# Attention scores as 32-row tiled products of four heads, and another order of work in the head of a two-layer kernel

## The chip, the cores and the metric

The kernel runs on all 8 cores of one Trainium2 chip. Every core works on its own 4 of the 32 sequences and shares nothing with the others. The time of a run is that of the slowest core, in microseconds on the device. An engine's name stands as the profile has it: PE is TensorE (PEld its loads of the stationary operand), DVE is VectorE, ACT is ScalarE, POOL is GpSimd, SP is the engine from whose queue most transfers are issued.

## The reference

Two layers, one after the other, over `x` of 32 sequences x 128 positions x 512 features; 16 heads of 32 features.

```
xn = layernorm(x); q, k, v = xn @ Wq + bq, xn @ Wk + bk, xn @ Wv + bv
# layer 0 (linear attention): k masked, q softmax over features, k softmax over positions
attn = einsum('bhse,bhsd->bhed', k, v);  y = einsum('bhtd,bhed->bhte', q, attn)
# layer 1 (full attention), per sequence and head
att = softmax(q @ k.T + (1 - mask) * -1e6);  y = att @ v
# both layers end alike
scale, shift = split(silu(cond) @ emb_W + emb_b)
h = layernorm(y) * (1 + scale) + shift;  x = x + silu(h) @ out_W + out_b
```

## The kernel before

A core's 4 sequences are two pairs. A unit is a pair in a layer, so there are four units u: 0 and 1 are the two pairs in layer 0, 2 and 3 the same pairs in layer 1. Everything is written out by hand: for each engine the program is one list of steps, and semaphores alone tie the lists together. A step that is listed early and waits holds up all that is listed behind it on its engine. In the names a digit in brackets is the pair or unit, then the sequence s of the pair, or a chunk of 128 features (c, 4 of them) or a half of the chunks.

The weights come as 32 pieces of 512 KB through a ring of four buffers (`raw`). SP issues the load of piece i when piece i-4 has been used up: a weight piece when its low part is formed, an embedding piece when its product is done. ACT rounds a piece to `w_hi` (`upper`), then POOL (`lower`) or DVE (`lower_weight`) forms the rest `w_lo`; a projection is w_hi x hi + w_lo x hi + w_hi x lo, each a product of type fp32r, 256 or 512 columns at a time. In layer 0 DVE takes three of the pieces and POOL the others.

The head of the program is the way to the first products: x lands, `x_stats(0)`, POOL's `root(0)`, `x_norm(0)`, `turn_x(0)` on PE, `x_scale(0)`, `x_parts(0)`, then `k0(0, .)` (keys of pair 0) and `q0(0, .)` (queries), which need `w_lo` and the rows of biases that `rows_parts` forms. Meanwhile POOL clears buffers (`clear_wide`), and `offsets()` multiplies two rows of one partition each.

The attention of layer 1, per pair: `k1` and `q1` give keys and queries with features in the partitions, four heads of 32 features in each chunk of 128. To get the scores of a single head out of a product over all 128 partitions, the other operand is `k_wide` or `q_wide`, cleared to zero, into which SP spreads the four heads by DMA (`spread_k`, `spread_q`), each at its own 128 of 512 columns. `rough(p, n)` forms scores with the query as rows (one product of 512 columns for the mask, one for q times k_wide), n being 4 s + c; `maxima(p, n)` reduces them on DVE to the negative maximum of each row; `turn_max(p)` transposes these, `split_shift(p)` splits them in two parts of bf16. `scores(p, n)` then makes the scores the other way round: three fp32r products of 512 columns, and four bf16 products of 128 columns that add the shift. `expose(p, n)` on ACT takes the exponential, and `times_v(p, n)` multiplies it by the values, in four products. In the list of PE, times_v(n - 2) stands behind scores(n), so that two chunks are in work while a third is scored; four banks (`chunk_bank`) go round.

`keep_warm` are products that nobody reads. The last unit's `y_read_out(3, s, part)` on DVE takes half of a sequence (two chunks) at a time.

Of the kernel before, what the change touches and what calls it, by code (L numbers as in the profile page):

```python
# [27 lines left out]
P = 128  # L28
B, T, D, E = 32, 128, 512, 1024
H, DH = 16, 32  # L30
C = D // P
# [32 lines left out]
ON_VECTOR = [PLACE["w", 0, KW, 0], PLACE["w", 0, QW, 0], PLACE["w", 0, QW, 1]]  # L64
# [12 lines left out]
def pair(u):  # L77
    return u % PAIRS
# [20 lines left out]
def build():  # L99
# [10 lines left out]
    mask_row_dram = dram("mask_row", [1, SEQS * T], I32)  # L110
    wide_dram = dram("wide", [4, D])
    out_dram = dram("out", [PAIRS, T, 2, D], kind="ExternalOutput")

    with ExitStack() as ctx:
# [21 lines left out]
        pick_q = sb("pick_q", [P, P], F32R)  # L136
        pick_off = sb("pick_off", [P, P], F32R)
        ident = sb("ident", [P, P])
# [24 lines left out]
        shift_q = sb("shift_q", [P, 2 * H])  # L163
        shift_rows = sb("shift_rows", [P, P], BF16)
        pick = sb("pick", [P, 2 * H], BF16)
        idle = sb("idle", [P, 1])
        k_wide = sb("k_wide", [P, C, 2, HC, T], F32R)


# [15 lines left out]
        prob = sb("prob", [P, 4, HC, T])  # L185
        v1 = sb("v1", [P, 2, H + WIDE - 1, V1])


        with ExitStack() as c:
            rows_raw = sb("rows_raw", [P, 2, D], c=c)  # L190
            rows_hi = sb("rows_hi", [P, 2, D], F32R, c=c)
            mask_row = sb("mask_row_sb", [P, SEQS * T], I32, c=c)
            ones = sb("ones", [P, P], c=c)
        q_wide = sb("q_wide", [P, 2, C, 2, HC, T], F32R)
# [32 lines left out]
        max_bank = bank_b[0:2 * H, 0, 0:P]  # L227
# [8 lines left out]
        def chunks_of(u, part):  # L236
# [4 lines left out]
        x_in = [sem(f"x_in{p}") for p in range(PAIRS)]  # L241
        ring_in = [sem(f"ring_in{r}") for r in range(RING)]
        (cols_in, rows_in, mask_cols_in, mask_row_in, wide_in, k_spread_in, q_spread_in, stored) = [
            sem(n) for n in "cols_in rows_in mask_cols_in mask_row_in wide_in k_spread_in q_spread_in stored".split()]

        (zeroed, ident_done, ones_done, consts_done, attn_cleared, rows_cleared, rows_step, offsets_formed, rows_done, mask_rows_done, valid_done,
         counted, cond_tanh_done, cond_done, off_done, pick_done, picks_cleared, wide_cleared, v_cleared, chain) = [
            sem(n) for n in (
                "zeroed ident_done ones_done consts_done attn_cleared rows_cleared rows_step offsets_formed rows_done mask_rows_done valid_done "
                "counted cond_tanh_done cond_done off_done pick_done picks_cleared wide_cleared v_cleared chain").split()]  # L250
# [57 lines left out]
        def _(sp):  # L308
# [5 lines left out]
            def spread_k(p):  # L314

                if p == 0:
                    sp.wait_ge(wide_cleared, 1)
                sp.wait_ge(khi_done, C * (p + 1))
                for j in range(HC):
                    part = slice(DH * j, DH * j + DH)  # L320
                    sp.dma_start(k_wide[part, :, :, j, :].bitcast(F32).rearrange("p c s t -> p (c s) t"),
                                 kT[part, 0].bitcast(F32).rearrange("p c s t -> p (c s) t")).then_inc(k_spread_in, 16)

            def spread_q(p):
                if p == 0:
# [12 lines left out]
            sp.dma_start(res[:, 0], x_dram[0]).then_inc(x_in[0], 16)  # L338
# [9 lines left out]
            all_embedding = PLACE["e", 1, EC - 1] + 1  # L348
            for i in range(RING, all_embedding - RING):
                load(i)  # L350
            spread_k(0)
            for i in range(all_embedding - RING, all_embedding):
                load(i)
            spread_q(0)
            for i in range(all_embedding, len(PIECES)):
                load(i)
            spread_k(1)
            spread_q(1)
# [5 lines left out]
        def _(pool):  # L364
# [41 lines left out]
            def clear_wide(tensor):  # L406
                nc.gpsimd.memset(tensor.bitcast(F32), 0.0).then_inc(wide_cleared, 1)

# [18 lines left out]
            nc.gpsimd.memset(pick_off[:].bitcast(F32), 0.0).then_inc(picks_cleared, 1)  # L427
            pool.wait_ge(consts_done, 2)
            root(0)

            lower(0, KW, 1)
# [5 lines left out]
            clear_wide(k_wide[:])  # L437
            clear_wide(q_wide[:, 1, 0:2])
            clear_wide(q_wide[:, 1, 2:4])
# [16 lines left out]
            lower(1, QW, 0)  # L456
            root(2)
            lower(1, QW, 1)

            pool.wait_ge(rows_done, 2)  # L460
            pool.wait_ge(mask_rows_done, 1)
            pool.wait_ge(counted, 1)
            lower(1, VW, 0)
            lower(1, VW, 1)
            clear_wide(q_wide[:, 0, 0:2])

            pool.wait_ge(y_done, 2 * PAIRS)
            nc.gpsimd.memset(v1[:], 1.0).then_inc(v_cleared, 1)
# [1031 lines left out]
```

## Time and profile before

| what | value |
|---|---|
| runs | 203.15 us median of 3 (202.46 to 203.90) |
| span of the profiled execution, slowest core (2) | 201.1 us |
| spans of all cores | 196.7 to 201.1 us |
| granted TensorE clock, mean of core 2 | 0.975 |

The span runs from the first to the last instruction of that core; the median of the runs stands 2.05 us above it, and that difference is taken as lying around the span. PE is the busiest engine. A matmul's busy time overlaps that of the next one, so durations of single matmuls are longer than the distance between their starts; the views in order of time give both.

### The profile page before, as it was taken

To read this page: it belongs to the slowest core of one execution; us is meant where nothing else is said; L and a number is where in the kernel's file an instruction comes from. 1 tells how busy PE (TensorE), PEld (TensorE's weight loads), DVE (VectorE), ACT (ScalarE), POOL (GpSimd) and SP (SyncE) were. 2 spreads that over 40 slices of the span, in tenths; PEclk is the share of its full clock that TensorE was granted. 3 is DMA by queue.
4 is the path that set the end of the run, shared out by engine and by line. 5 is a ranking of instruction groups with operands and counts; after the bars stand their busy time and mean duration, and the time that the engine had idled before them with its cause. 6 is when DMAs were issued, how large, how long until landed. Compare 5 with 4: busy or idle time off the path is not lost.

```text
span 201.1 us, 3529 instructions; the slowest of 8 cores (196.7 to 201.1 us)
## 1 busy us (share of the span) xinstructions
PE 176.5 (88%) x1128; PEld 145.8 (72%) x1128; DVE 141.8 (71%) x280; ACT 64.5 (32%) x104; POOL 74.6 (37%) x73
## 2 busy tenths in 40 slices
PE   6647809999997888869989799999999999999993
PEld 6647707766896666768949467678999787788971
DVE  4489998896598999877795539842657897223771
ACT  0292141116425137364124100355322410334440
POOL 2259775490091823919890201104614020201100
PEclk9996976999999999999999999999999999999999
DMA  4999056326884060231458995000005093100002
GB/s 98 284 318 337 23 183 236 108 100 209 259 259 114 7 205 1 68 140 46 166 108 226 256 195 161 0 3 0 0 3 104 11 173 83 52 3 0 0 0 104
DMA packets 12331, 23.35 MB, mean 116 GB/s; under 512 B 1173, under 2 KB 7317, under 8 KB 12186
## 3 DMA queue, kind: packets, MB, share of 16 engines
q1 hardware_dynamic: 12024, 23.09, 40.4%
q8 instruction: 9, 0.15, 0.3%
q10 hardware_dynamic: 290, 0.05, 0.2%
q14 instruction: 8, 0.07, 0.1%
HBM read 18.94 MB, written 1.05 MB: 99 GB/s over the span
## 4 chain that ended last, share of the span: by engine, by line
PE 57%; DVE 24%; issue 8%; DMA 6%; POOL 1%; ACT 1%; DVEq 1%; SPq 0%; POOLq 0%; ACTq 0%
PE bank_y L839 4%; PE bank_y L953 4%; DMA raw<-stream 4%; PE bank_t L953 4%; PE bank_t L860 4%; DVE rows_raw L1295 3%; PE bank_a L928 3%; PE bank_a L736 3%; PE bank_a L715 3%; PE bank_b L928 3%; PE bank_b L715 3%; DMA res<-x 3%; DVE yz L1216 2%; DVE xt L1079 2%; PE bank_b L736 2%
## 5 line engine op out<-in xcount | busy, mean ns | idle before, releaser
L402 POOL TENSOR_TENSOR w_lo<-raw,w_hi 128x1024 fp32r<-128x1024 f32 x13 | 32.0, 2477 | 27.5 <-ACT w_hi L497 27.5
L736 PE MATMUL bank_a<-xT_hi,w_hi 128*128 128x256 f32 x64 | 17.2, 300 | 2.8 <-DVE xT_hi L1095 2.8
L497 ACT CAST w_hi<-raw 128x1024 fp32r<-128x1024 f32 x16 | 16.1, 1043 | 7.7 <-PE bank_a L757 4.7
L412 POOL TENSOR_TENSOR v<-v,cols_sb 128x512 f32<-128x512 f32 x4 | 4.5, 1117 | 33.9 <-DVE v L1148 33.9
L736 PE MATMUL bank_a<-xT_hi,w_lo 128*128 128x256 f32 x64 | 16.8, 293 | 0.0
L736 PEld LDWEIGHTS bank_a<-xT_hi,w_hi 128*128 128x128 f32 x64 | 12.7, 199 | 3.1 <-issue 3.1
L692 PE MATMUL bank_a<-ident 128*128 128x128 f32 x80 | 11.9, 318 | 1.9 <-POOL ident L421 1.9
L692 PEld LDWEIGHTS bank_a<-ident 128*128 128x128 f32 x80 | 11.5, 233 | 1.9 <-issue 1.9
L736 PEld LDWEIGHTS bank_a<-xT_hi,w_lo 128*128 128x128 f32 x64 | 12.8, 200 | 0.0
L1216 DVE TENSOR_SCALAR yz<-yz,y_moments,y_rstd 128x512 f32<-128x512 f32 x8 | 10.0, 1248 | 3.6 <-POOL y_rstd L379 3.6
L715 PE MATMUL bank_b<-w_hi,xT_hi 128*128 128x512 f32 x16 | 7.5, 470 | 5.5 <-DVE bias_rows L1302 5.5
L376 POOL TENSOR_TENSOR y_rstd<-y_moments,eps 128x1 f32<-128x1 f32 x8 | 1.9, 239 | 25.6 <-DVE y_moments L1212 25.6
L741 PE MATMUL bank_a<-xT_lo,w_hi 128*128 128x256 f32 x64 | 11.0, 296 | 0.0
L591 ACT ACTIVATE prob<-bank_a,score_off 128x512 f32<-128x512 f32 x8 | 5.5, 688 | 15.9 <-PE bank_a L932 15.7
L1226 DVE TENSOR_SCALAR yz<-bank_y,film 128x128 f32<-128x128 f32 x28 | 9.5, 399 | 1.1 <-PE bank_y L825 1.1
L1201 DVE RECIPROCAL y_sum<-bank_y 128x16 f32<-128x16 f32 (+1 forms) x5 | 1.2, 233 | 12.6 <-PE bank_y L953 12.6
L715 PE MATMUL bank_a<-w_hi,xT_hi 128*128 128x512 f32 x24 | 9.7, 403 | 0.0
L388 POOL TENSOR_TENSOR res<-res,wide_rows 128x1024 f32<-128x1024 f32 x4 | 9.7, 2429 | 0.0
L741 PEld LDWEIGHTS bank_a<-xT_lo,w_hi 128*128 128x128 f32 x64 | 9.4, 203 | 0.3 <-issue 0.2
L860 PE MATMUL bank_t<-raw,cond_pad 128*32 128x512 f32 x64 | 8.3, 603 | 1.3 <-DMA raw<-stream 1.3
L715 PE MATMUL bank_a<-w_lo,xT_hi 128*128 128x512 f32 x24 | 9.4, 392 | 0.0
L715 PEld LDWEIGHTS bank_b<-w_hi,xT_hi 128*128 128x128 f32 x16 | 3.5, 221 | 7.1 <-issue 6.5
(189 smaller groups left out, 477.9 us busy)
## 6 DMA issues: line engine op xcount, KB each, us to landing
raw<-stream SPq DMA_DIRECT2D x32, 512.0 KB, 5.4
q_wide<-qT SPq DMA_DIRECT2D x8, 256.0 KB, 6.5
res<-x SPq DMA_DIRECT2D x2, 512.0 KB, 8.5
wide_rows<-wide SPq DMA_DIRECT2D x1, 1024.0 KB, 14.2
k_wide<-kT SPq DMA_DIRECT2D x8, 128.0 KB, 2.8
out<-res SPq DMA_DIRECT2D x4, 256.0 KB, 2.1
cols_sb<-cols ACTq DMA_DIRECT2D x1, 46.0 KB, 8.7
mask_cols_sb<-mask_cols ACTq DMA_DIRECT2D x1, 2.0 KB, 5.7
```

The costliest lines, as they stand in the source:

```text
L388: nc.gpsimd.tensor_tensor(out=res[:, pair(u)], in0=res[:, pair(u)], in1=wide[:, n:n + 1, :].broadcast_to([P, 2, D]), op=ALU.add).then_inc( ...
L402: nc.gpsimd.tensor_tensor(out=w_lo[:, m, 2 * h:2 * h + 2].rearrange("p c d -> p (c d)"), in0=raw[:, slot_of(i)], in1=w_hi[:, m, 2 * h:2 * ...
L497: nc.scalar.copy(w_hi[:, m, 2 * h:2 * h + 2].rearrange("p c d -> p (c d)"), raw[:, slot_of(i)]).then_inc(w_upper, 1)
L692: nc.tensor.matmul(bank_a[:, 1, 0:P], ident[:], ident[:], start=True, stop=True)
L715: nc.tensor.matmul(out, lhs_hi(c, s), w[:, m, c, :], start=(c == 0 and w is w_hi), stop=False)
L736: nc.tensor.matmul(out, w[:, m, c, f * P:(f + 1) * P], xT_hi[:, c].rearrange("p s t -> p (s t)"), start=(c == 0 and w is w_hi), stop=False)
L741: last = nc.tensor.matmul(out, w_hi[:, m, c, f * P:(f + 1) * P], xT_lo[:, c].rearrange("p s t -> p (s t)"), start=False, stop=(stop and c ...
L860: last = nc.tensor.matmul(bank_t[tile * DH:(tile + 1) * DH, 0], cond_pad[:, k + j, :], raw[:, slot_of(pieces[j]), h * D:(h + 1) * D], star ...
L928: nc.tensor.matmul(bank, kT[:, ks, c, s, :], q_wide[:, qs, c, s].rearrange("p h t -> p (h t)"), start=(k == 0), stop=False)
L953: last = nc.tensor.matmul(bank[:, c // 2, k * V1:(k + WIDE) * V1], prob[:, n % 4, h, :], v1[:, s, c * HC + h:c * HC + h + WIDE, :].rearran ...
L1216: nc.vector.tensor_scalar(yz[:, s], yz[:, s], y_moments[:, s, 0:1], y_rstd[:, s:s + 1], ALU.subtract, ALU.mult).then_inc(y_normed, 1)
L1226: last = nc.vector.tensor_scalar(z[:, s, c], z_bank(u, s, c), film[:, layer(u), 0, c, n:n + 1], film[:, layer(u), 1, c, n:n + 1], ALU.mult ...
```

## The change

- `rough` and `scores` take each head by itself: 32 partitions of the stationary operand against the same 32 of the moving one, 128 columns, head j of every chunk into bank j. A call covers all four chunks of a sequence: `rough(p, s)` is 4 products of 512 columns and 16 of 128, `scores(p, s)` is 48 fp32r products and 16 bf16 ones of 128 columns. Neighbours in the list always differ in j, so in partitions and in bank.
- `k_wide`, `q_wide`, their clears on POOL and the 16 spreading DMAs are gone. The mask's offsets come as a broadcast load (`off_raw`) and are split on DVE (`offset_rows`); small selection tables are made there too (`picks_by_quad`). The maxima are copied to a second half (`max_copied`), and `split_shift` covers 128 partitions instead of 32.
- One signal stands for 64 products, where before it was one for 7: exponentials start when all four banks of a sequence are scored. `times_v(p, s, j)` takes head j of all four chunks, and the y of a sequence is complete only with the last of them. `scores(p, 1)` waits for the exponentials of `scores(p, 0)`, and stands behind the whole of times_v(p, 0, .).
- In the head: x of pair 0 comes in two halves; ACT does a tanh of one column before all else; DVE takes `lower_weight(KW, 1)` from POOL, and both `rows_parts` stand before the query weights; `offsets()` is gone; in `by_columns` the products with w_lo come last and wait for it by themselves; the clears of `attn` and `v1` stand before `root(0)`; `silu_of_condition` stands before `k_shift(0, 0)`.
- In layer 1, `v_rows(2, 1)` moves ahead of the second `rough`, `turn_x(3)` and `v_rows(3, 1)` ahead of `turn_max`, and `turn_y(3, 0)` behind all of `times_v`.

```diff
-ON_VECTOR = [PLACE["w", 0, KW, 0], PLACE["w", 0, QW, 0], PLACE["w", 0, QW, 1]]
+ON_VECTOR = [PLACE["w", 0, m, h] for m in (KW, QW) for h in range(2)]
...
+            sp.dma_start(res[:, 0, 0], x_dram[0][:, 0]).then_inc(x_in[0], 16)
+            sp.dma_start(res[:, 0, 1], x_dram[0][:, 1]).then_inc(x_second_in, 16)
...
-            spread_k(0)
...
+            sp.dma_start(off_raw[:], mask_off_dram.broadcast_to([P, SEQS * T])).then_inc(off_in, 16)
...
+            nc.gpsimd.memset(v1[:], 1.0).then_inc(v_cleared, 1)
+            pool.wait_ge(consts_done, 2)
+            root(0)
             lower(0, VW, 0)
...
+            nc.scalar.activation(warm_act[:], eps[:, 0:1], ACT.Tanh)
             upper(0, KW, 0)
...
+            def rough(p, s):
...
+                    pe.wait_ge(max_done, 8 * p + 4)
                 t0 = (2 * p + s) * T
+                for j in range(HC):
+                    nc.tensor.matmul(chunk_bank[j], pick_off[head(j), :],
+                                     off_rows[head(j), t0:t0 + T].unsqueeze(1).broadcast_to([DH, C, T]),
+                                     start=True, stop=False)
+                for c in range(C):
+                    for j in range(HC):
+                        last = nc.tensor.matmul(chunk_bank[j][:, c * T:(c + 1) * T], qT[head(j), 0, c, s, :], kT[head(j), 0, c, s, :],
+                                                start=False, stop=(c == C - 1))
+                last.then_inc(rough_done, 1)
...
+            def scores(p, s):
+
+                if s == 0:
                     pe.wait_ge(shift_split, p + 1)
+                    pe.wait_ge(pick_done, 1)
+                else:
+                    pe.wait_ge(exp_done, 8 * p + 4)
+                for c in range(C):
+                    for k, (ks, qs) in enumerate(((0, 0), (0, 1), (1, 0))):
+                        for j in range(HC):
+                            nc.tensor.matmul(chunk_bank[j][:, c * T:(c + 1) * T], kT[head(j), ks, c, s, :], qT[head(j), qs, c, s, :],
+                                             start=(k == 0), stop=False)
...
+            rough(0, 0)
             turn_embedding(1)
...
             v_rows(2, 1)
+            rough(0, 1)
+            turn_x(3)
             turn_max(0)
...
+            scores(0, 0)
+            for j in range(HC):
+                times_v(0, 0, j)
+            scores(0, 1)
             k1(1, 0)
...
+            for j in range(HC):
+                times_v(0, 1, j)
...
+                if s == 1:
+                    dve.wait_ge(max_done, 8 * (p + 1))
+                    nc.vector.tensor_copy(shift_q[:, :, 2 * C:4 * C], shift_q[:, :, 0:2 * C]).then_inc(max_copied, 1)
...
-                    dve.wait_ge(pv_done, 8 * pair(u) + 4 * s + 2 * at.stop)
+                    dve.wait_ge(pv_done, 8 * pair(u) + 4 * s + 4)
...
+            def offset_rows():
+
+                dve.wait_ge(off_in, 16)
+                link(nc.vector.tensor_scalar(off_raw[:], off_raw[:], 1.0, SCORE_OFF, ALU.subtract, ALU.mult))
+                link(nc.vector.tensor_copy(off_hi[:], off_raw[:]))
+                nc.vector.scalar_tensor_tensor(out=off_rows[:], in0=off_hi[:].bitcast(F32), scalar=off_is_lo[:], in1=off_raw[:],
+                                               op0=ALU.mult, op1=ALU.add).then_inc(off_rows_done, 1)
...
+            lower_weight(KW, 1)
             rows_parts(1)
-            offsets()
+            rows_parts(0)
             lower_weight(QW, 0)
             lower_weight(QW, 1)
-            rows_parts(0)
+            silu_of_condition()
             k_shift(0, 0)
```

PE in layer 1, pair 0, from the maxima's products to the first scores. `bank_a` and `bank_b` are the four banks in pairs. Before:

```order
L908 MATMUL bank_b<-bias_rows,pick_off 128x512 [waits k_spread_in,qlo_done,qhi_done]
L910 MATMUL bank_b<-k_wide,qT 128x512
...
L868 MATMUL bank_t<-ident,xt 128x128 [waits emb_copied]
...
L908 MATMUL bank_b<-bias_rows,pick_off 128x512 [waits max_done]
...
L916 MATMUL bank_b<-ident,shift_q 32x128 [waits max_done]
...
L928 MATMUL bank_a<-q_wide,kT 128x512 [waits shift_split,q_spread_in,pick_done]
L928 MATMUL bank_a<-q_wide,kT 128x512 x2
L932 MATMUL bank_a<-shift_rows,pick 128x128 x4
```

The same place in the changed kernel:

```order
L873 MATMUL bank_b<-off_rows,pick_off 128x512 x2
L878 MATMUL bank_a<-kT,qT 128x128 x2
L878 MATMUL bank_b<-kT,qT 128x128 x2
...
L835 MATMUL bank_t<-ident,xt 128x128 [waits emb_copied]
...
L678 MATMUL bank_t<-w_hi,xT_hi 128x512 [waits klo_done,emb_read]
...
L873 MATMUL bank_a<-off_rows,pick_off 128x512 [waits max_done]
...
L885 MATMUL bank_b<-ident,shift_q 128x128 [waits max_copied]
L897 MATMUL bank_a<-qT,kT 128x128 [waits shift_split,pick_done]
L897 MATMUL bank_a<-qT,kT 128x128
L897 MATMUL bank_b<-qT,kT 128x128 x2
```

The value rows (L678, before at L715) moved in between the two halves of the maxima's products, and there they wait for `emb_read`, which DVE gives between its own two halves.

DVE in the head, from the low parts of x to the first maximum of the keys. Before:

```order
L1100 TENSOR_TENSOR xT_lo<-xt,xT_hi 128x512 [waits xhi_v]
L1302 SCALAR_TENSOR_TENSOR bias_rows<-rows_hi,row_is_lo,rows_raw 128x512 [waits rows_step,zeroed]
L1295 TENSOR_SCALAR rows_raw<-rows_raw 1x512 [waits rows_in]
L1295 TENSOR_SCALAR rows_raw<-rows_raw 1x512
L1106 TENSOR_TENSOR w_lo<-raw,w_hi 128x1024 [waits w_upper] x2
L1302 SCALAR_TENSOR_TENSOR bias_rows<-rows_hi,row_is_lo,rows_raw 128x512 [waits rows_step,zeroed]
L1113 TENSOR_REDUCE k_max<-bank_a 128x4 [waits k_done]
```

The same place in the changed kernel:

```order
L1065 TENSOR_TENSOR xT_lo<-xt,xT_hi 128x512 [waits xhi_v]
L1071 TENSOR_TENSOR w_lo<-raw,w_hi 128x1024 [waits w_upper]
L1286 SCALAR_TENSOR_TENSOR bias_rows<-rows_hi,row_is_lo,rows_raw 128x512 [waits rows_step,zeroed] x2
L1071 TENSOR_TENSOR w_lo<-raw,w_hi 128x1024 [waits w_upper] x2
L1277 SCALAR_TENSOR_TENSOR cond_t<-cond_t,cols_sb 128x32 [waits cond_tanh_done,zeroed]
L1279 TENSOR_SCALAR cond_pad<-cond_t 128x8x4 [waits chain]
L1078 TENSOR_REDUCE k_max<-bank_a 128x4 [waits k_done]
```

The two rows_raw steps are gone, a weight's low part and the two small steps for the condition came in, and the bias rows are ahead of the query weights.

## Rows read from the trace of the kernel before

**Rows 1.** The page: busy time and share of each engine.

```profile
PE 176.5 (88%) x1128; PEld 145.8 (72%) x1128; DVE 141.8 (71%) x280; ACT 64.5 (32%) x104; POOL 74.6 (37%) x73
```

**Rows 2.** The page: chain that ended last, by engine.

```profile
PE 57%; DVE 24%; issue 8%; DMA 6%; POOL 1%; ACT 1%; DVEq 1%; SPq 0%; POOLq 0%; ACTq 0%
```

**Rows 3.** Waits of PE: for whom, us in total, times, longest.

```profile
PE bank_b L715 <- DVE bias_rows L1302: 5.5, 1, 5.5
...
PE bank_t L860 <- DMA raw<-stream: 1.3, 1, 1.3
```

**Rows 4.** POOL in order of time, head: start, us, what, [idle before].

```profile
12.41 2.45 POOL L402 TENSOR_TENSOR w_lo<-raw,w_hi 128x1024 fp32r<-128x1024 f32 x1 [2.67 <-ACT w_hi L497]
...
16.70 3.52 POOL L407 MEMSET k_wide<- 128x4096 f32 x1
20.14 3.56 POOL L407 MEMSET q_wide<- 128x2048 f32 x2
26.36 5.45 POOL L402 TENSOR_TENSOR w_lo<-raw,w_hi 128x1024 fp32r<-128x1024 f32 x2 [2.65 <-ACT w_hi L497]
```

**Rows 5.** DVE in order of time, head.

```profile
13.65 2.40 DVE L1095 CAST xT_hi<-xt 128x512 fp32r<-128x512 f32 x1
...
17.94 6.50 DVE L1295 TENSOR_SCALAR rows_raw<-rows_raw 1x512 f32<-1x512 f32 x2
24.47 2.36 DVE L1106 TENSOR_TENSOR w_lo<-raw,w_hi 128x1024 fp32r<-128x1024 f32 x2
26.75 2.83 DVE L1302 SCALAR_TENSOR_TENSOR bias_rows<-rows_hi,row_is_lo,rows_raw 128x512 fp32r<-128x512 f32 x1
...
48.17 0.43 DVE L1095 CAST xT_hi<-xt 128x512 fp32r<-128x512 f32 x1
```

**Rows 6.** ACT in order of time: the table load, and the first exponential.

```profile
8.97 1.28 ACT L497 ACT_TABLE_LOAD   x1 [8.97 <-DMA raw<-stream]
...
130.67 0.69 ACT L591 ACTIVATE prob<-bank_a,score_off 128x512 f32<-128x512 f32 x1
```

**Rows 7.** PE in order of time: head, behind an L860, near the end.

```profile
16.20 0.36 PE L736 MATMUL bank_a<-xT_hi,w_hi 128*128 128x256 f32 x1 [2.80 <-DVE xT_hi L1095]
...
19.24 0.41 PE L736 MATMUL bank_a<-xT_hi,w_lo 128*128 128x256 f32 x1
19.46 0.41 PE L736 MATMUL bank_a<-xT_hi,w_hi 128*128 128x256 f32 x1
...
113.57 0.50 PE L839 MATMUL bank_y<-w_hi,u_hi 128*128 128x512 f32 x1
113.91 0.40 PE L839 MATMUL bank_y<-w_lo,u_hi 128*128 128x512 f32 x1
...
187.70 3.76 PE L692 MATMUL bank_a<-ident 128*128 128x128 f32 x32
```

**Rows 8.** Busy time by stretch: us, then PE, PEld, DVE, ACT, POOL; PEclk, DMA.

```profile
30.00:52.00 22.00, 22.00 (x119) 15.10 (x119) 16.88 (x32) 6.93 (x11) 9.46 (x7) 0.91 0.49 156
```

**Rows 9.** The chain in order of time: start, us on the chain, what.

```profile
103.64 1.04 PE bank_t L860 x8
...
130.57 0.76 PE bank_a L928 x3
131.34 0.24 PE bank_a L932 x4
...
132.56 0.92 PE bank_y L953 x8
...
144.34 0.96 PE bank_a L736 x8
```

**Rows 10.** One line's instructions: ns min/median/max, first and last start.

```profile
L860 PE MATMUL bank_t<-raw,cond_pad x64: 589/592/617, 34.9 to 119.8; 128*32 128x512 f32 x64
```

**Rows 11.** DVE in order of time: maxima of pair 0; the last y.

```profile
121.87 1.26 DVE L1178 TENSOR_REDUCE shift_q<-bank_b 128x4 f32<-128x512 f32 x2
...
188.86 0.43 DVE L1208 BATCH_NORM_STATS2 y_stats<-yz 128x6 f32<-128x256 f32 x1
```

More of the change, by code:

```diff
@@ L661, in _ @@
             x_upper(3)
[L662 to L667 removed]
+            for j in range(HC):
+                expose(0, 0, j)
+            upper(1, OW, 0)
+            upper(1, OW, 1)
+            for j in range(HC):
+                expose(0, 1, j)
             k_upper(1, 0)
@@ L676, in _ @@
             u_upper(2, 1)
-            for n in range(2 * C):
-                expose(1, n)
+            for s in range(2):
+                for j in range(HC):
+                    expose(1, s, j)
             for s in range(2):
@@ L1037, in _ @@
             v_rows(3, 0)
-            for n in range(C):
-                rough(1, n)
+            rough(1, 0)
             out_rows(2, 0)
-            for n in range(C, 2 * C):
-                rough(1, n)
+            rough(1, 1)
             out_rows(2, 1)
+            v_rows(3, 1)
             turn_max(1)
-            v_rows(3, 1)
-            for n in range(2 * C):
-                scores(1, n)
-                if n >= 2:
-                    times_v(1, n - 2)
+            scores(1, 0)
+            for j in range(HC):
+                times_v(1, 0, j)
+            scores(1, 1)
+            for j in range(HC):
+                times_v(1, 1, j)
             turn_y(3, 0)
-            times_v(1, 2 * C - 2)
-            times_v(1, 2 * C - 1)
             keep_warm(WARM_TAIL)
@@ L1399, in _ @@
             x_stats(3)
-            for n in range(C):
-                maxima(0, n)
+            maxima(0, 0)
             read_embedding(1)
             x_norm(3)
-            for n in range(C, 2 * C):
-                maxima(0, n)
-            dve.wait_ge(pick_done, 2)
+            v_read_out(2, 1)
+            maxima(0, 1)
             split_shift(0)
-            v_read_out(2, 1)
             x_scale(3)
@@ L1427, in _ @@
             u_lower(2, 1)
-            for n in range(2 * C):
-                maxima(1, n)
+            maxima(1, 0)
             out_add(2, 0)
+            maxima(1, 1)
+            out_add(2, 1)
+            v_read_out(3, 1)
             split_shift(1)
-            v_read_out(3, 1)
-            out_add(2, 1)
             y_read_out(3, 0, 0)
```

263 lines of the change are left out of this document (103 added, 160 removed).

## The prediction

> **What bounds the kernel now.** First the busy shares: PE 88%, with DVE at 71% behind it [rows 1]. Then the chain that ended last: over half of it is PE, a quarter DVE [rows 2], so work taken from PE counts, if DVE doesn't then end last. Third the waits of PE: by far the longest, 5.5 us, is for the row of biases in the head [rows 3]. The stretch from 30 to 52 us behind it has PE busy throughout [rows 8].
>
> Why that wait is there is read from DVE and POOL side by side. DVE's one-partition step L1295 took 6.50 us for two instructions while POOL cleared k_wide and q_wide from 16.70 to 23.70 [rows 4, 5]. The rounding of x (L1095) took 2.40 us under POOL's L402 and what follows it, and 0.43 us later with POOL idle; the bias row at 26.75 took 2.83 us under another L402 [rows 4, 5]. DVE's subtraction L1106 took its usual 1.2 us each. So some steps of DVE that read and write only SBUF stand still until POOL's instruction is over, and others don't.
>
> All sums are on the profiled span of 201.1 us; the median run is 2.05 us more, and I add that unchanged: a saving in the span is taken off 203.15.
>
> **The head.** The table load (1.28 us, [rows 6]) goes under the wait for the first piece; x in halves lets the first statistics go ahead, worth one of them, 0.65 us. With POOL idle the rounding of x takes 0.43 instead of 2.40 us. Together: k0 starts at about 16.2 - 0.65 - 1.97 = 13.6, less 0.3 that the earlier rounding of the first piece gives, 13.3 us. It then waits for the low part of the second key piece, now on DVE: the rest of x's low parts to 14.5, that piece (1.2 us) to 15.7, bias rows (an estimate of 0.7 us each: 512 columns, as a maximum of 0.6 [rows 11]) to 16.5 and 17.2. The three blocks of 13 products that remain of k0 took 5.7 us before, between 39 x 0.12 and 39 x 0.213: the latter distance is that of the 1.2 GHz level, the former of 2.4 GHz [rows 7, 9]. I leave 5.7 and have k0 end at 22.2. DVE forms the query pieces from 17.2 to 19.6 (2.36 us, [rows 5]), so q0 needn't wait: it starts at 22.2, not 29.73. That is 7.5 us. The stretch behind it had a mean clock of 0.91 [rows 8], so 4 of 22 us at the low level and 2 us lost, right behind the wait. Behind it PE is full, but DVE is nearly so: it has from the first k_shift to the second value row 17.4 us of work and waits, gets about 2 us of `offset_rows` on top, and its two small steps for the condition may now stand under a POOL L402. Walking both lists, DVE is ready for turn_q's condition at 39.3 and PE at 39.0, against 48.8 before. I take **8.5 us** for the head; 7 if the small steps stall as L1295 did, 9.6 if nothing does.
>
> The clears on POOL cost nothing otherwise, except before the y of pair 1: behind POOL's y_root(1, 1) stands now the 2.5 us bias_res(2) in place of a 1.8 us clear, and DVE's y_norm waits for it: **+0.5**. The spread DMAs were hardly waited for: the 1.3 us for a piece [rows 3] follows from the ring, whose load is issued when embed(1, 0) is done in both kernels; I leave it.
>
> **The new products.** Nothing in the trace splits the 128 rows. Bounds: one after another, an fp32r product costs 0.12 us (its distance at 256 columns, [rows 9]) and a bf16 one 0.06 (0.24 for four), plain float32 0.23 (0.92 for four in two instructions each). The nearest row for products side by side is the embedding's: four products, 32 columns of the array each, as eight instructions of 0.592 us each, take 1.04 us together [rows 9, 10]. An instruction of plain float32 on 128 columns takes 0.117 us (L692, 32 in 3.76, [rows 7]), so on 512 some 0.45, and eight one after another would be 3.6. So four groups do run together there. I take four row groups as one product: a quad of fp32r costs 0.12, of bf16 0.06. Going over to another tiling costs 0.1 us: behind L860 the distance is 0.34 instead of 0.23 [rows 7]. Then S, one call of scores, is 12 x 0.12 + 4 x 0.06 + 0.2 = 1.9 us, against four chunks of 0.76 + 0.24 = 4.0 before [rows 9]. R, one call of rough, is 0.23 + 4 x 0.12 + 0.2 = 0.9, against 4 x 0.46 = 1.85. Bounds for a quad: 0.06 below, 0.48 (no overlap) above.
>
> The Trainium skill ("TensorE: Matmul & The Clock Gate", Part 3) gives a measured gain of 3.07 for four 32-row products of 512 columns, not 4. By it a quad would be 0.16 us, S 2.4 and the sum below 2 us worse, 199.8.
>
> **What the order gives back.** Walked on the clock of the profile.
> Pair 0: DVE ends x_stats(3) at 121.96, then four maxima of 0.6 each ([rows 11]: two in 1.26, overlapping) to 124.4 and the embedding to 124.7. Only then may v_rows(2, 1) start on PE: 127.5; second rough 128.4; four maxima 130.9; copy 0.2, turn_max 0.3, the two split steps 0.6 and their hops: scores at 132.3 instead of 129.4, **+2.9**. So the R saved isn't gained; DVE ends last. Each sequence then is S + 0.85 (first exponential, 0.69 [rows 6], and hops, PE idle) + 3.68 (four heads by the values, as 0.92 [rows 9]; narrower products don't help if loads of weights set the pace). Before, a pair was 8 x (1.0 + 0.92) = 15.5 with the idle bits. Now 2 x 6.4 = 12.9, k1(1, 0) between as before: k1(1, 1) starts at 148.1 instead of 147.54. **Pair 0: +0.6.**
> Pair 1: rough(1, 1) waits for DVE's maxima to 165.9, the copy stands at 169.8, but split_shift is listed behind v_read_out(3, 1), which wants the value rows at 172.45: scores at 174.0 instead of 172.4. Two sequences: 186.9. There turn_y(3, 0) comes only now; z_form(3, 0) on DVE wants it and is listed ahead of y_read_out(3, 1, .), whose two halves (1.17 each, the last ending at 189.29 before, [rows 11]) both stand behind the last product. Walk: 187.4, 188.1, 190.4, aggregate and POOL's root 191.8, y_norm 192.45, turn_y(3, 1) at 192.6 instead of 191.49. keep_warm (3.76 us, [rows 7]) used to fill all of this; now PE idles 1.7 us behind it. **Pair 1 and tail: +1.1.**
>
> New idle stretches of about 3 us stand ahead of v_rows(2, 1) and of scores(0, 0). After 2.8 us idle [rows 7] PE soon fell to 1.2 GHz for 3.4 us in the head, which costs half of what is run there, 1.5 us; after shorter waits it didn't fall. I put **+1.0** for two such chances.
>
> Sum: -8.5 + 0.5 + 0.6 + 1.1 + 1.0 = -5.3: span 195.8, time 203.15 - 5.3 = **197.8 us**. A quad's price enters 4 S and two exposed R: 56 quads. At 0.06 that is 3.4 us less, with the best head 193.3; at 0.215 the whole gain is gone.
>
> **Rivals.**
> 1. *Short fp32r products are no cheaper than plain float32*, 0.23 us a quad although four run together. For: every fp32r product of before has 256 columns or more, and all of 128 or fewer are plain. Against: in these rows the time follows the columns. 56 x 0.11 = 6.1 more: 203.9, no change.
> 2. *Row groups don't overlap*, slower. The rows of overlap split columns, where each product loads 32 columns of weights; here each loads 128, sixteen loads where one was. S = 48 x 0.12 + 16 x 0.06 + 0.2 = 6.9, R = 0.92 + 1.92 + 0.2 = 3.0: 4 x 5.0 + 2 x 2.1 = 24 more: 222. It decides from a quad of 0.215, which is a factor of overlap below 2.2. This is also the case in which the change doesn't do what it says. The skill's same page (LDWEIGHTS) says that a load of 32 rows takes as long as one of 128; with loads one by one it is this rival. The overlap of the loads in the trace is shown only for 32 columns.
> 3. *DVE sets the head*: offset_rows, the condition's steps and the masks stall under POOL one after another, or pieces land late; the head gives 4.5 instead of 8.5: 201.8.
>
> **Chances.** Forecast 0.55, rival 1 0.2, rival 2 0.1, rival 3 0.15. The runs of the kernel spread by 0.7%, so 1% is about what a measurement can tell. Faster by over 1% (under 201.1): most of the forecast, and a third of rival 3 and of rival 1's lower side, 0.62; within 1%: 0.2; slower: rival 2 and rival 1's upper side, 0.18. The range leaves out rival 2 and the best corners: 192 to 205.
>
> **What the new profile would show.** No wait for bias_rows, q0's first product near 22; DVE's copies of the maxima and the idle of PE ahead of scores(0, 0), 3 us; in scores, four products starting within 0.03 us and the next four 0.12 behind (0.23: rival 1; 0.48: rival 2); about 0.8 us of PE idle behind each scores; turn_y(3, 1) 5.7 us behind the last times_v. The forecast is wrong if the head doesn't start q0 before 25, or if a call of scores takes over 2.7 us.

## The result, and the profile after

The changed kernel takes **221.32 us** (median of 4 runs, 220.81 to 221.72) against 203.19 us for the kernel before (202.46 to 203.9): ratio 1.088, 95% interval [1.084, 1.093]. The forecast was 197.8 with a range of 192 to 205. In some executions the cores of one die are longer at a lower granted clock; ratios with an interval go by the other executions alone, and of e9 below there is only one such. The time lies near the 222 us of rival 2 (row groups that don't overlap), but that is a coincidence: the row groups do overlap, and the time went elsewhere.

The page of after, in the order in which before was read: span, busy shares, PE and the granted clock in 40 slices of 5.5 us, and the chain that ended last (compare [rows 1, 2]).

```profile
span 220.2 us, 3864 instructions; the slowest of 8 cores (206.7 to 220.2 us)
PE 186.6 (85%) x1320; PEld 159.8 (73%) x1320; DVE 137.4 (62%) x286; ACT 63.4 (29%) x105; POOL 60.8 (28%) x67
PE   6959898899798955978996856979997895989994
PEclk9988999999999979996999585557999998555599
PE 47%; DVE 26%; issue 10%; DMA 8%; POOL 3%; ACT 3%; DVEq 1%; SPq 0%; POOLq 0%; ACTq 0%
```

PE is busy 10 us longer than before although it has less to do. The reason stands under it: in two stretches the clock row shows 5 instead of 9, which is the 1.2 GHz level. Busy time by stretch says the same (columns: stretch, us, then PE, PEld, DVE, ACT, POOL, the granted clock, DMA share, GB/s):

```profile
125.00:133.00 8.00, 4.87 (x39) 3.35 (x37) 4.38 (x10) 1.64 (x3) 1.04 (x1) 0.71 0.01 2
133.00:144.00 11.00, 10.06 (x96) 9.90 (x96) 2.84 (x10) 4.30 (x6) 2.35 (x1) 0.50 0.01 1
144.00:151.50 7.50, 6.34 (x78) 6.12 (x79) 4.32 (x6) 2.42 (x4) 3.05 (x3) 0.50 0.00 0
151.50:165.00 13.50, 13.50 (x118) 13.46 (x117) 6.31 (x15) 2.52 (x6) 3.10 (x3) 1.00 0.00 1
185.00:209.00 24.00, 22.11 (x162) 21.78 (x159) 5.74 (x20) 6.37 (x12) 0.74 (x2) 0.51 0.01 1
```

On this core (6) the low level lasts from 131.0 to 151.5 and from 185.6 to 209.5 us, with 6.8 us more from 120.8. Before, in the profiled core, it was low in the head, at 17 to 20 and 27 to 34 us, and not again until 201. All eight cores show the first long stretch after, and six of them the second.

PE in order of time: the first call of rough at 2.4 GHz, then scores(0, 0) and its value products at 1.2 GHz.

```profile
117.75 0.23 PE L878 MATMUL bank_a<-kT,qT 32*128 32x128 f32 x2
117.76 0.22 PE L878 MATMUL bank_b<-kT,qT 32*128 32x128 f32 x2
117.81 0.28 PE L878 MATMUL bank_a<-kT,qT 32*128 32x128 f32 x2
117.92 0.28 PE L878 MATMUL bank_a<-kT,qT 32*128 32x128 f32 x2
118.03 0.28 PE L878 MATMUL bank_a<-kT,qT 32*128 32x128 f32 x2
...
132.87 0.48 PE L897 MATMUL bank_a<-qT,kT 32*128 32x128 f32 x2 [1.11 <-DVE shift_rows L1158]
133.12 0.45 PE L897 MATMUL bank_a<-qT,kT 32*128 32x128 f32 x2
133.33 0.45 PE L897 MATMUL bank_a<-qT,kT 32*128 32x128 f32 x2
...
137.17 7.01 PE L922 MATMUL bank_y<-v,prob 128*128 128x99 f32 x32 [0.94 <-ACT prob L554]
```

Two products into bank_a and two into bank_b start within 0.01 us of each other, and from 117.81 on the next four follow every 0.11 us: the row groups run together, at the price that was forecast (0.12). At the low level the distance is 0.21. The 32 value products take 7.01 us; eight of them took 0.92 before, 3.68 for 32 [rows 9].

Waits of PE that are new against [rows 3], where that for bias_rows stood; it is gone:

```profile
PE bank_a L897 <- DVE shift_rows L1158: 2.9, 2, 1.7
PE bank_t L678 <- DVE emb L1248: 2.8, 1, 2.8
PE bank_a L705 <- DVE xT_lo L1065: 2.8, 2, 2.3
PE bank_b L885 <- DVE shift_q L1151: 2.0, 1, 2.0
PE bank_y L922 <- ACT prob L554: 1.9, 2, 0.9
PE bank_a L700 <- ACT prob L554: 1.2, 1, 1.2
```

Last the head: q0's first product starts at 22.45 with no wait. DVE and POOL in order of time show what happens to that lead at x_parts(2):

```profile
22.45 0.39 PE L678 MATMUL bank_b<-w_hi,xT_hi 128*128 128x512 f32 x1
...
83.56 0.69 DVE L1062 TENSOR_TENSOR xT_lo<-xt,xT_hi 128x512 fp32r<-128x512 f32 x1
84.06 5.19 POOL L381 TENSOR_TENSOR w_lo<-raw,w_hi 128x1024 fp32r<-128x1024 f32 x2 [4.89 <-ACT w_hi L461]
84.16 2.85 DVE L1065 TENSOR_TENSOR xT_lo<-xt,xT_hi 128x512 fp32r<-128x512 f32 x1
87.15 0.59 PE L705 MATMUL bank_a<-xT_lo,w_hi 128*128 128x256 f32 x3 [2.25 <-DVE xT_lo L1065]
```

The same kind of step (L1062) took 0.69 us a moment earlier, and this one 0.69 us in before (at 90.56, with POOL's step starting 0.3 us behind it). Here POOL starts 0.1 us ahead and DVE's step ends about when POOL's first of two does.

### The profile page after: what moved, and what is told of

It is laid out like the page before. It is cut to its first block, busy times and chain, and to the rows that moved or that the text cites. A ratio compares the mean times of both kernels' runs of the same rounds, so it can differ in the third digit from the quotient of the medians.

```text
span 220.2 us, 3864 instructions; the slowest of 8 cores (206.7 to 220.2 us)
## 1 busy us (share of the span) xinstructions
PE 186.6 (85%) x1320; PEld 159.8 (73%) x1320; DVE 137.4 (62%) x286; ACT 63.4 (29%) x105; POOL 60.8 (28%) x67
## 4 chain that ended last, share of the span: by engine, by line
PE 47%; DVE 26%; issue 10%; DMA 8%; POOL 3%; ACT 3%; DVEq 1%; SPq 0%; POOLq 0%; ACTq 0%
DMA raw<-stream 8%; PE bank_y L922 6%; PE bank_t L922 5%; PE bank_a L897 4%; DVE shift_q L1146 3%; PE bank_y L806 3%; PE bank_a L655 3%; PE bank_t L678 3%; PE bank_t L827 2%; POOL w_lo L381 2%; PE bank_a L678 2%; DVE xt L1044 2%; PE bank_a L705 2%; PE bank_a L710 1%; PE bank_a L700 1%
## 5 line engine op out<-in xcount | busy, mean ns | idle before, releaser
L381 POOL TENSOR_TENSOR w_lo<-raw,w_hi 128x1024 fp32r<-128x1024 f32 x12 | 29.0, 2433 | 38.7 <-ACT w_hi L461 38.7
L922 PE MATMUL bank_y<-v,prob 128*128 128x99 f32 (+2 forms) x64 | 14.0, 416 | 1.9 <-ACT prob L554 1.9
L922 PEld LDWEIGHTS bank_y<-v,prob 128*128 128x128 f32 x64 | 13.8, 332 | 2.1 <-issue 2.1
L700 PE MATMUL bank_a<-xT_hi,w_hi 128*128 128x256 f32 x64 | 11.8, 310 | 3.0 <-ACT xT_hi L475 1.9
L897 PE MATMUL bank_a<-qT,kT 32*128 32x128 f32 x96 | 11.4, 389 | 2.9 <-DVE shift_rows L1158 2.9
L897 PEld LDWEIGHTS bank_a<-qT,kT 32*128 32x128 f32 x96 | 10.8, 295 | 3.6 <-issue 3.4
L922 PE MATMUL bank_t<-v,prob 128*128 128x99 f32 (+2 forms) x64 | 10.7, 345 | 0.9 <-ACT prob L554 0.9
L897 PE MATMUL bank_b<-qT,kT 32*128 32x128 f32 x96 | 11.4, 390 | 0.0
L922 PEld LDWEIGHTS bank_t<-v,prob 128*128 128x128 f32 x64 | 10.6, 262 | 1.1 <-issue 1.1
L710 PE MATMUL bank_a<-xT_hi,w_lo 128*128 128x256 f32 x64 | 11.2, 302 | 0.0
```

Of the source, the lines that this page charges most:

```text
L381: nc.gpsimd.tensor_tensor(out=w_lo[:, m, 2 * h:2 * h + 2].rearrange("p c d -> p (c d)"), in0=raw[:, slot_of(i)], in1=w_hi[:, m, 2 * h:2 * ...
L700: nc.tensor.matmul(out, w_hi[:, m, c, f * P:(f + 1) * P], xT_hi[:, c].rearrange("p s t -> p (s t)"), start=(c == 0), stop=False)
L710: last = nc.tensor.matmul(out, w_lo[:, m, c, f * P:(f + 1) * P], xT_hi[:, c].rearrange("p s t -> p (s t)"), start=False, stop=(stop and c ...
L897: nc.tensor.matmul(chunk_bank[j][:, c * T:(c + 1) * T], kT[head(j), ks, c, s, :], qT[head(j), qs, c, s, :], start=(k == 0), stop=False)
L922: last = nc.tensor.matmul(bank[:, c // 2, k * V1:(k + wide_by) * V1], prob[:, s, j, c, :], v1[:, s, c * HC + j:c * HC + j + wide_by, :].re ...
```

## Experiments

Two theories stood against each other. **Gaps**: PE's new idle stretches of 0.9 to 2.8 us around the maxima and scores let the clock fall and keep it down. **Products**: the tiled products, or the value products of 33 to 99 columns, do it by themselves. All kernels were timed beside the kernel before on the same chip (203.1 to 203.6 us).

### Gaps filled, value products wide, both

```diff
+            def fill(products):
+                for _ in range(products):
+                    nc.tensor.matmul(bank_t[:, 0, 0:P], ident[:], ident[:], start=True, stop=True)
...
+            fill(22)
             v_rows(2, 1)
             rough(0, 1)
             turn_x(3)
+            fill(16)
             turn_max(0)
+            fill(8)
             scores(0, 0)
+            fill(6)
...
-                wide_by = min(WIDE, HC - j)
+                wide_by = WIDE
```

The first part is e1, the last two lines are e2, all of it e3. In e2 and e3 the wide products overwrite parts of other heads, so their output is another one; the number of products is the same.

> The changed kernel with unread plain products of 128 columns (as in keep_warm) put into the places where TensorE sat idle in layer 1: 22 ahead of v_rows(2, 1), 16 and 8 around turn_max(0), 8 and 6 ahead of the two rough of pair 1, 12 ahead of scores(1, 0), 6 behind each scores. All three theories agree that the loss is in the granted clock (51 us of the slowest core at 1.2 GHz in layer 1, worth some 25 us). Theory 'gaps' (the idle stretches of 1 to 3 us drop the clock): the clock stays up, about 197 us. Theory 'narrow value products' (times_v with 66 and 33 columns instead of 99 keeps it low): the clock still falls in the scoring, about 218 us. Theory 'row-tiled products' (four 32-row products don't hold the clock): the same, 218 us; it falls 2 us into scores.

> The changed kernel with every product of times_v 99 columns wide, as before the change; heads 2 and 3 of a chunk then overwrite parts of neighbouring heads, so the output is changed. Theory 'narrow value products': the value block holds the clock or gives it back, about 200 us. Theory 'gaps': the clock falls in the idle stretches as before, no recovery theory for the blocks behind; 215 to 221. Theory 'row-tiled products': the clock falls in scores, and comes back in the value block if that is wide enough: 208 to 221.

> Both edits of the other two runs: idle stretches filled, times_v 99 columns wide (output changed). If gaps and narrow value products are all there is, the clock stays at 2.4 GHz and the time is about 197, the forecast. If row-tiled products themselves drop the clock, it still falls in each scores, and the time stays above 205.

Measured: e1 **209.22 us**, ratio 1.029 [1.023, 1.036], and the clock is full in all cores between 104 and 198 us. e2 **213.43**, 1.051 [1.045, 1.057]: in all eight cores the first long stretch lasts 6.8 to 10.2 us where after's lasted 17 to 20.5. e3 **209.66**, 1.028 [1.021, 1.034], as e1. So the gaps are needed for the fall, and once the clock is down the narrower value products keep it there longer. With the gaps filled the width is worth nothing. The 213.43 of e2 alone would also fit tiled products that lower the clock; e1 and e3, with the same tiled products at the full clock, don't. Both are 12 us above the 197 that was expected, though the clock is as expected: a dummy product is plain float32, two instructions, 0.22 us together, so the fillers took 22 us where the waits that they went into add up to 13.9 in after. e6 below has about half as many.

### The kernel before with after's head

Before gets x in halves, the table load, the four pieces on DVE and the offset rows; its clears of k_wide and q_wide go behind bias_res(1) on POOL.

```diff
-            clear_wide(k_wide[:])
-            clear_wide(q_wide[:, 1, 0:2])
-            clear_wide(q_wide[:, 1, 2:4])
             lower(0, VW, 0)
...
             bias_res(1)
+            clear_wide(k_wide[:])
+            clear_wide(q_wide[:, 1, 0:2])
+            clear_wide(q_wide[:, 1, 2:4])
```

> The kernel before with the changed kernel's head alone: x in halves, early table load, KW half 1 on VectorE, w_lo products last, no offsets(), clears of the wide tiles moved behind bias_res(1), the mask offsets formed by offset_rows behind x_norm(2). Scores and maxima as before. By the step of the prediction on the head: turn_q(0) 7 us earlier (41.8 measured in the changed kernel against 48.8), the rest as before: 196 us. Rival: the moved clears stall VectorE's steps at 45 to 52 us and the embedding pieces land late, 199 to 200.

Measured: **203.87 us**, ratio 1.002 [0.998, 1.007], where 196 was expected: nothing. This doesn't price the head alone, since the clears had to go somewhere. DVE and POOL in order of time, and PE's longest wait:

```profile
38.08 3.52 POOL L418 MEMSET k_wide<- 128x4096 f32 x1
41.52 3.56 POOL L418 MEMSET q_wide<- 128x2048 f32 x2
...
38.08 7.03 DVE L1296 TENSOR_SCALAR score_off<-cols_sb 128x4 f32<-128x4 f32 x1
38.15 6.96 DVE L1159 TENSOR_TENSOR v<-bank_a,wide_rows 128x512 f32<-128x512 f32 x2
39.35 5.76 DVE L1103 TENSOR_SCALAR xt<-bank_b,cols_sb 128x256 f32<-128x256 f32 x2
...
PE bank_a L809 <- DVE v L1159: 4.9, 1, 4.9
```

q0 starts at 23.2 us here. But L1296, a step on four columns from SBUF to SBUF that takes 0.16 us in after, starts with the first clear and is over with the last, at 45.11. The two steps on value rows (0.69 us each elsewhere) and the one on x are recorded as begun behind it and end with it: DVE lets nothing out ahead of the step that POOL stalls. PE waits 4.9 us for the value rows, then runs at the low level from 43.8 to 50.6, and the early start is handed back 20 us later. So a step on 16 bytes a partition carries the whole price of a 7 us run of POOL steps.

### Fitted fillers, narrow value products alone, another order

e6 has the fillers of e1 at about half their numbers (12, 8, 4, 4, 4, 5, 4, 7, 4, 4). e4 is before with `WIDE = 1`. e7 is after in another order, e8 the same with 3, 4, 4, 5, 4 and 4 dummy products in the gaps that are left:

```diff
             out_rows(1, 0)
+            rough(0, 0)
             out_rows(1, 1)
             embed(1, 6)
-            rough(0, 0)
+            rough(0, 1)
             turn_embedding(1)
             v_rows(2, 1)
-            rough(0, 1)
-            turn_x(3)
             turn_max(0)
+            turn_x(3)
             scores(0, 0)
...
             v_rows(3, 0)
+            v_rows(3, 1)
             rough(1, 0)
...
             for j in range(HC):
                 times_v(1, 1, j)
-            turn_y(3, 0)
+                if j == 1:
+                    turn_y(3, 0)
```

DVE's list follows: maxima(0, 0) ahead of out_add(1, 0), x_stats(3) and read_embedding(1) ahead of maxima(0, 1), v_read_out(3, 1) ahead of maxima(1, 0).

> The changed kernel with dummy products in the same idle places of PE as in the first filled kernel, but about half as many in each (12, 8, 4, 4, 4, 5, 4, 7, 4, 4), since one dummy product took 0.22 us there and the fillers, some 22 us together, were longer than the 12.5 us of gaps. Theory (idle gaps of 1 to 3 us drop TensorE's clock, and the lower clock is the larger part of the loss): the clock stays at full speed as in the longer filled kernel and the overlong part is gone, 200 to 203 us. Rival (the fillers help because of their number, a long unbroken run of broad products): shorter fillers leave low stretches again, 207 us or more.

> The kernel before with WIDE = 1, so every value product of the scores stage writes 33 columns instead of up to 99; the output is the same. Theory of gaps: the kernel before has no gaps of over 1 us there, so the narrow products alone change nothing: 202.5 to 204 us, granted clock as before. Rival (narrow products by themselves let the clock fall): low stretches between 130 and 190 us and 207 us or more. If loads of weights pace the value products, 32 of them still take about 3.5 us.

> The changed kernel with no dummy product, but another order: on PE rough(0, 0) ahead of out_rows(1, 1), so that the maxima on DVE lie beside that and embed(1, 6); rough(0, 1) ahead of turn_embedding(1) and v_rows(2, 1); v_rows(3, 1) ahead of rough(1, 0); turn_y(3, 0) in the middle of the last value products; DVE's list follows. Theory: scores(0, 0) starts at about 124.5 instead of 132.9 us, the gaps of 2.8 and 2.0 us ahead of it are gone, the clock falls for less; 201 to 208 us. Rival (the low clock comes from the tiled products or the 0.9 us gaps behind each scores, not from the long gaps ahead): the low stretches of 20 us stay, only moved, and the time is 212 us or more.

> The reordered kernel of this set with dummy products in the gaps that are left: 3 ahead of scores(0, 0), 4 behind each scores, 5 ahead of scores(1, 0). Theory: the clock stays full and the earlier start of scores counts whole: 196 to 200 us, below both kernels. Rival (DVE or ACT sets the end after the reordering, or PE is only moved to wait elsewhere): no better than the fitted fillers alone, 201 or more.

Measured: e6 **202.8 us**, ratio 0.997 [0.994, 1.000]. e4 **203.41**, 1.002 [0.998, 1.005]. e7 **202.83**, 0.996 [0.992, 0.999]. e8 **194.35**, 0.956 [0.951, 0.962]. Busy time from 118 to 151 us in e6, e4, e7 and e8, in this order:

```profile
118.00:151.00 33.00, 32.34 (x370) 30.61 (x371) 19.58 (x46) 10.04 (x17) 10.08 (x10) 1.00 0.01 1
```

```profile
118.00:151.00 33.00, 32.76 (x226) 26.18 (x225) 20.20 (x45) 10.47 (x16) 7.46 (x8) 1.00 0.22 43
```

```profile
118.00:151.00 33.00, 29.77 (x339) 28.11 (x336) 21.49 (x49) 11.46 (x20) 10.47 (x10) 0.95 0.01 1
```

```profile
118.00:151.00 33.00, 31.87 (x348) 30.17 (x349) 22.14 (x52) 12.19 (x23) 10.50 (x10) 1.00 0.01 1
```

The theory of the products falls twice: in e6 and e8 the tiled products run at the full clock, and in e4 value products of 33 columns do too. e7 has no dummy product at all, and its first call of scores also runs at the full clock. Dummy work that computes nothing makes the changed kernel 18.5 us faster (221.32 to 202.8). A call of scores is then

```profile
129.67 0.33 PE L902 MATMUL bank_a<-qT,kT 32*128 32x128 f32 x2 [0.21 <-DVE shift_rows L1173]
...
130.89 0.33 PE L902 MATMUL bank_a<-qT,kT 32*128 32x128 f32 x2
```

where the fourth and last chunk begins 1.22 us behind the first: 0.41 a chunk, 1.6 for the call and a little for the way over to other products; 1.9 was forecast, 4.0 before. e7 says that the order costs as much: scores(0, 0) starts at 124.8 us, 8 us earlier than in after, and the time is that of e6 without a filler, though the clock still falls in it twice (at 134.1 for 3.4 us and at 168.2 for 17.1 in the profiled core; four cores have a stretch of 17), with no wait of PE above 1.2 us from 113 us on. e8 has both, and is 8.5 us faster than either, better than the 196 to 200 that were expected.

### Which gaps

e9 has e6's fillers in the three long gaps alone, e10 in the seven short ones alone.

> The changed kernel with dummy products in the three long gaps alone: 12 ahead of v_rows(2, 1) (2.8 us idle), 8 ahead of turn_max(0) (2.0), 7 ahead of scores(1, 0) (1.7). With the fitted fillers in all ten gaps it took 202.8 us, without any 221.3. Theory A (a gap of 2 us or more starts each fall, the short ones are harmless): nearly all comes back, 202.5 to 205 us, granted clock full between 118 and 190. Theory B (the gaps of about 1 us beside scores and their narrow products keep the clock down or start a fall of their own): low stretches remain around scores and the time is 208 to 215 us.

> The other seven of the ten fillers alone: 4 ahead of scores(0, 0), 4 behind scores(0, 0), (0, 1), (1, 0) and (1, 1), 5 ahead of rough(1, 0), 4 ahead of rough(1, 1); the three long gaps stay idle. Theory A: the clock still falls twice, at 120 and 131 us and near 185 us, for 10 us or more each, 212 to 219 us. Theory B: it falls only right behind the long gaps, for 3.4 or 6.8 us, since the scores stage keeps PE without gaps: 205 to 210 us.

Measured: e9 **214.14 us** (1.053 to the 203.33 of before, without an interval; its four executions lie from 212.94 to 217.94, median 215.29), e10 **210.81**, ratio 1.038 [1.030, 1.046]. Stretches of e9, then of e10:

```profile
118.00:128.00 10.00, 9.79 (x100) 8.53 (x97) 7.34 (x17) 1.59 (x3) 1.94 (x3) 1.00 0.01 2
128.00:151.00 23.00, 19.54 (x205) 18.83 (x204) 9.29 (x21) 8.09 (x14) 5.39 (x4) 0.63 0.01 1
```

```profile
118.00:128.00 10.00, 7.11 (x40) 5.12 (x44) 5.00 (x14) 0.59 (x1) 0.90 (x2) 0.68 0.00 0
128.00:151.00 23.00, 20.89 (x246) 19.92 (x247) 11.57 (x24) 9.01 (x15) 6.47 (x5) 0.77 0.01 1
```

Theory A falls; theory B has the mechanism right and e9 within its 208 to 215, while e10 lies 0.8 us above its 205 to 210. With the long gaps filled the clock of the profiled core is full until 131.7 and then falls beside scores, where the gaps are 0.9 to 1.2 us; seven of eight cores show such a stretch of 17 us, beginning at 125 to 132. With the short ones filled it falls behind the long gaps, for 3.4 to 10 us, and comes back earlier. So filling the short gaps gives more (10.5 us) than filling the long ones (7.2, or 6.0 by the median of its four), and both together give 18.5.

### POOL's long steps moved

```diff
+            pool.wait_ge(y_normed, PAIRS)
             lower(1, KW, 0)
...
             root(2)
+            pool.wait_ge(x_normed, 6)
             lower(1, QW, 1)
+            pool.wait_ge(xlo_done, 6)
             lower(1, VW, 0)
...
+            pool.wait_ge(y_normed, 2 * PAIRS)
             bias_res(2)
```

This is put into e8 (e11) and into the kernel before (e12).

> The reordered and filled kernel (194.35 us) with three groups of POOL's 2.4 us steps moved off steps of DVE on which PE waits, by waits on POOL alone: layer 1's lower parts of the key weights behind y_norm(0, 1), those of the second query piece behind x_norm(2), those of the value weights behind the low parts of x_parts(2), bias_res(2) behind y_norm(1, 1). Theory (those DVE steps stand still until POOL's instruction ends: 2.94 for 1.0 at x_norm(2), 2.85 for 0.69 at the second low part of x, 2.49 for 0.55 and 2.08 for 1.1 at y_norm): each takes its usual time, PE's wait of 2.3 us for xT_lo is gone, 190 to 192.5 us. Rival (another wait, such as that for the streamed weights or for PE's own work, is late right behind it): the stalls go but the time is 193.5 us or more.

> The kernel before with the same waits on POOL that took the reordered kernel from 194.35 to 190.0 us: its steps for the layer 1 weights and ahead of bias_res(2) moved behind y_norm(0, 1), x_norm(2), the low parts of x_parts(2) and y_norm(1, 1). Nothing else is changed: zero-padded products, spreading DMAs, the old head. In the profile of before one of these stalls is there, x_norm(2) with 2.95 us instead of 1.0, xT_lo is not stalled. Theory (the gain of the moved steps is POOL's and has nothing to do with the products): x_norm(2) takes 1.0 us and about 1.5 to 2.5 us come off, 201 to 202 us. Rival (PE in before is full enough to absorb it, or the clear of q_wide that is now later holds up y_norm): 203 to 205 us.

Measured: e11 **190.0 us**, ratio 0.933 [0.927, 0.939], the fastest version. e12 **200.62**, ratio 0.989 [0.985, 0.992]. DVE in order of time, first in e12 at x_norm(2), then in e11, where x_norm(2), the low parts of x and the second y_norm now take their usual time:

```profile
84.84 1.00 DVE L1083 TENSOR_SCALAR xt<-res,moments,rstd 128x512 f32<-128x512 f32 x2 [0.42 <-POOL rstd L371]
```

```profile
78.31 1.00 DVE L1059 TENSOR_SCALAR xt<-res,moments,rstd 128x512 f32<-128x512 f32 x2 [0.44 <-POOL rstd L350]
...
82.69 0.68 DVE L1080 TENSOR_TENSOR xT_lo<-xt,xT_hi 128x512 fp32r<-128x512 f32 x1
...
93.54 0.55 DVE L1221 TENSOR_SCALAR yz<-yz,y_moments,y_rstd 128x512 f32<-128x512 f32 x1 [0.85 <-POOL y_rstd L358]
```

Nothing was taken from POOL or DVE; only when POOL starts is changed, and 4.35 us come off. In e12 the stall that before had there (2.95 us) is gone, and 2.7 us come off, a little more than the 1.5 to 2.5 expected. Where rough(0, 0) starts, in before, after and e11:

```profile
120.31 0.50 PE L908 MATMUL bank_b<-bias_rows,pick_off 128*128 128x512 f32 x1
```

```profile
117.41 0.51 PE L873 MATMUL bank_a<-off_rows,pick_off 32*128 32x512 f32 x2
```

```profile
107.74 0.50 PE L881 MATMUL bank_a<-off_rows,pick_off 32*128 32x512 f32 x2
```

In e11 out_rows(1, 1) and embed(1, 6), 3.0 and 1.0 us, now stand behind it; with them ahead, as in the old order, it would be 111.7 (an estimate from these rows): 8.6 us ahead of before, where after was 2.9 ahead. Of the 8.6, 2.7 are what the same waits give the kernel before (e12 has it at 117.6).

## Why the prediction was wrong, by its own steps

**The failed step is "I put +1.0 for two such chances"**, the price of the new idle stretches. The places were named rightly, ahead of v_rows(2, 1) (2.8 us) and of scores(0, 0) (2.0 and 1.1). The price was taken from a fall of 3.4 us in the head of before, where broad products follow the wait; the fall of 6.8 us at 27.3 there was left out. Here the clock stayed down for 20.5 and 23.9 us, with 6.8 more, and e6 puts 18.5 us on it, net of what its dummy products cost. Two things were left out: the gaps of 0.9 to 1.2 us that the prediction itself had behind every scores call ("0.85, PE idle"), which e9 shows to bring the clock down without any long gap; and the narrow products behind them, with which it comes back late (e2). "After shorter waits it didn't fall" was read from stretches of one core in which PE was otherwise full, and was carried over to one in which it wasn't. It doesn't hold for all cores of before either: behind a wait of 2.3 us, cores 1, 4 and 7 fall for 3.4 us and the other five, the profiled one among them, don't. PE of core 1, then its stretch:

```profile
86.12 1.38 PE L701 MATMUL bank_b<-ident,xt 128*128 128x128 f32 x8 [2.33 <-DVE xt L1079]
```

```profile
86.70:90.10 3.40, 3.40 (x19) 3.40 (x18) 2.38 (x5) 3.17 (x5) 0.44 (x1) 0.50 0.33 125
```

**The head (-8.5)** came for the most part, and then wasn't kept. q0 at 22.45 (22.2 forecast), turn_q at 41.80 (48.76 before): 7.0. At x_norm(2) the lead was 7.3, at rough(0, 0) it was 2.9 of the 8.0 that the sum has there. Of the 5.1 that are missing, 1.2 were never gained, 2.2 went at x_parts(2) under POOL, and 1.7 are half of the 3.4 us at the low level at 100. y_norm(1, 1) under bias_res(2) took 2.49 us, but under a clear it had taken 1.93 in before, so the +0.5 of the walk was right. These are leads of the slowest core; over all cores rough(0, 0) starts at 116.0 to 120.3 in before and at 111.5 to 118.2 in after. e11 confirms that POOL holds these steps up: with them free the lead is 8.6, and still 5.9 against e12, which has the same waits. The prediction knew the mechanism from [rows 4, 5] and used it in the head alone. It also read from L1106 at 24.47 that some steps are spared, but POOL was idle beside it, from 23.70 to 26.36 [rows 4]. It didn't ask which steps a lead of 7 us would bring under POOL further on. The Trainium skill ("GPSIMD Engine Reference", 1. Specifications) names DVE steps with two SBUF inputs, or in a two-port mode, as those that contend with GpSimd; L1065 has two SBUF inputs, and by that rule (the trace agrees, 2.85 for 0.69) it could have been marked beforehand. Not every meeting stalls, though: L1302, also with two SBUF inputs, took 2.83 us in before beside POOL's L402 [rows 5], but its usual time beside the clear of k_wide from 16.70 on [rows 4]:

```profile
17.17 0.74 DVE L1302 SCALAR_TENSOR_TENSOR bias_rows<-rows_hi,row_is_lo,rows_raw 128x512 fp32r<-128x512 f32 x1
```


**The products** were right: the quad at 0.11 instead of 0.12, S about 1.7 instead of 1.9, overlap in full. The estimate of 0.16 us by the Trainium skill ("TensorE: Matmul & The Clock Gate", Part 3, the measured gain of 3.07 at 512 columns) was not met here: 0.11 us for four products of 128 columns is about what one fp32r product was estimated at. By the Trainium skill ("TensorE: Matmul & The Clock Gate", LDWEIGHTS) a load of 32 rows takes as long as one of 128; the trace agrees, 188 ns in e6 against 190 in before (L928). Yet rival 2 doesn't follow from it, since four such loads run side by side as the products do. PEld in order of time in e6, where the next four start 0.11 us later:

```profile
129.64 0.21 PEld L902 LDWEIGHTS bank_a<-qT,kT 32*128 32x128 f32 x2 [0.37 <-issue]
129.67 0.18 PEld L902 LDWEIGHTS bank_b<-qT,kT 32*128 32x128 f32 x2
129.75 0.22 PEld L902 LDWEIGHTS bank_a<-qT,kT 32*128 32x128 f32 x2
```


**The order (+0.6 and +1.1)** held in form: e6 starts scores(0, 0) 12.7 us behind rough(0, 0), where 12.0 were walked; turn_y(3, 1) stands 6.0 us behind the end of the last times_v in e6, 5.7 forecast. From rough(0, 0) to turn_y(3, 1) e6 takes 74.5 us, 72.9 were walked; the fillers' excess is in this.

So e6 closes the sum. The forecast without its clock term is a span of 194.8; e6 has 200.9, 6.1 more: 4.7 from the lead that wasn't there (3.3 of 8.0 at rough(0, 0)), 1.6 from the stages behind, 0.2 less at the end. Rivals 1 and 2 fell by the quad, and that the time came out at rival 2's 222 is chance. Rival 3 had the right engine in the wrong place: DVE under POOL took 2.2 us of the head's gain, but at 84 us and not in the head. What stays open is why both long stretches end just where they do: k1(1, 0) and keep_warm run as the clock returns, but no run separates them.

## What to carry to other kernels

Before giving PE faster products, lay out what it waits for behind each one. Where a stage of PE turns into short bursts with gaps of about 1 us, price the whole stage at half clock, and either reorder it so that independent products cover the gaps (e8: 8.5 us over dummy products alone) or fill the gaps with dummy ones. When a change moves one engine ahead by some us, list the long steps of the other engines and ask which steps will now stand beside them; a wait put on the idle engine can be worth more than the change (4.35 us here).

## What the hardware showed that was not expected

- Four tiled fp32r products of 32 rows and 128 columns, one for each row group and bank, start every 0.11 us at 2.4 GHz and every 0.21 at 1.2 GHz, loads of weights included; 0.41 us for a chunk of three fp32r quads and one of bf16.
- Gaps of 0.9 to 1.2 us are enough for a fall of 17 us (e9); gaps of 1.7 to 2.8 us with the short ones filled cost stretches of 3.4 to 10 us (e10).
- A DVE step on four columns stood for 7.03 us under POOL's clears, and three steps behind it, two of which read PSUM, ended only with it (e5). Whether such a step that reads PSUM would be stalled by itself was not seen.
- A DVE step with two SBUF inputs took 2.85 us where POOL's two-input step started 0.1 us ahead of it, and 0.69 where POOL started 0.3 us behind (after and before).
